# RWKV block with a routed expert layer: first tile ahead of the rest of the setup, expert weights from slot 14 on, last tile combined by quarters

**Trace summary.** How to read it: one execution, slowest core, us unless ns; L and a number is a source line. 1 busy time by engine, 2 the same in 40 slices (tenths; PEclk the granted TensorE clock), 3 DMA queues, 4 the chain that set the end, 5 groups by cost and what they waited for, 6 DMA issues and landing times.

```text
span 898.4 us, 20858 instructions
## 1 busy us (share of the span) xinstructions
PE 746.3 (83%) x6172; PEld 607.1 (68%) x6172; DVE 600.2 (67%) x1782; ACT 432.5 (48%) x1063; POOL 530.1 (59%) x594
## 2 busy tenths in 40 slices
PE   1375776779898999888989999899999999999930
PEld 1144363649686877768777979697869888878830
DVE  2486998889688796977797868797987541212221
ACT  3545665245545465463636455555554453344420
POOL 4175566366464557676645666766556475446773
PEclk9978896979999999998999999999999999999975
DMA  6634435044534437253424354434135564546541
GB/s 180 198 96 140 129 123 193 20 148 133 183 92 132 119 113 200 71 154 95 136 96 125 99 142 85 126 93 122 61 103 142 131 154 111 130 104 145 132 124 41
DMA packets 168638, 110.56 MB, mean 123 GB/s; under 512 B 95939, under 2 KB 140107, under 8 KB 168534
## 3 DMA queue, kind: packets, MB, share of 16 engines
q1 hardware_dynamic: 132694, 76.69, 29.7%
q0 software_dynamic: 8192, 16.79, 7.5%
q10 hardware_dynamic: 27648, 15.74, 6.2%
HBM read 24.22 MB, written 65.01 MB: 99 GB/s over the span
## 4 chain that ended last, share of the span: by engine, by line
PE 55%; DVE 18%; issue 7%; POOL 7%; ACT 5%; ACTq 3%; DMA 3%; SPq 2%; POOLq 0%; DVEq 0%
PE bank L1230 54%; POOL yg L605 4%; ACTq L747 2%; DVE prod L910 2%; DVE y L920 2%; DMA yg<-in_L_ffn_bfc 2%; DVE grs L947 1%; DVE gsq L942 1%; POOL rows L588 1%; ACT ob L754 1%; DVE y L953 1%; DVE gtm L945 1%; DVE y L919 1%; PE bank L1279 1%; DVE state L900 1%
## 5 line engine op out<-in xcount | busy, mean ns | idle before, releaser
L1230 PE MATMUL bank<-wexp,hid 128*128 (+1 forms) x1920 | 261.1, 279 | 1.8 <-ACT yw L732 1.0
L1230 PEld LDWEIGHTS bank<-wexp,hid 128*128 128x128 f32 x1920 | 241.6, 192 | 12.7 <-issue 4.1
L726 ACT ACTIVATE hid<-bank 128x512 f32<-128x512 f32 x240 | 141.7, 594 | 178.5 <-PE bank L1230 151.3
L1230 PE MATMUL bank<-kv,toep 128*128 128x256 f32 x512 | 144.6, 408 | 27.2 <-DVE prod L910 11.4
L1230 PE MATMUL bank<-xX,wexp 128*128 128x128 f16 x2112 | 153.1, 220 | 4.2 <-issue 1.9
L588 POOL DMA_INDIRECT rows<-xhl,slots x128 | 127.4, 996 | 37.0 <-issue 37.0
L605 POOL DMA_INDIRECT yg<-rows,slots x128 | 124.0, 969 | 37.7 <-issue 36.6
L564 POOL TENSOR_TENSOR kv<-rkv 128x512 f32<-128x512 f32 x128 | 137.2, 1088 | 10.2 <-PE bank L1230 10.1
L1230 PEld LDWEIGHTS bank<-xX,wexp 128*128 x2112 | 126.6, 98 | 18.1 <-issue 6.7
L1230 PEld LDWEIGHTS bank<-kv,toep 128*128 128x128 f32 x512 | 92.7, 199 | 45.3 <-issue 25.0
L910 DVE TENSOR_TENSOR prod<-bank,rkv 128x512 f32<-128x512 f32 x128 | 86.9, 679 | 8.3 <-PE bank L1230 8.1
(11 more groups left out here) (184 smaller groups left out, 1106.9 us busy)
## 6 DMA issues: line engine op xcount, KB each, us to landing
rows<-zeros SPq DMA_DIRECT2D x140, 256.0 KB, 3.4
rows<-yw ACTq DMA_DIRECT2D x176, 64.0 KB
shared<-yw ACTq DMA_DIRECT2D x16, 256.0 KB
acc<-shared SPq DMA_DIRECT2D x16, 256.0 KB
out<-ob SPq DMA_DIRECT2D x16, 256.0 KB
xres<-in_L_attn_x SPq DMA_DIRECT2D x7, 512.0 KB, 7.1
xX<-rows SPq DMA_TRANSPOSE x176
yg<-in_L_ffn_Wfc SPq DMA_DIRECT2D x8, 256.0 KB, 2.7
```

The source lines that it names most:

```text
L726: act.activation(hid[:, n % 2, j, :], bkF[j % 2][:, :], ACT.Gelu_apprx_tanh, scale=FC_DESCALE)\
L1230: return pe.matmul(o, lhsT, rhs, start=start, stop=stop, **k)
```

**Old kernel.**

| What | Before |
| --- | --- |
| Median of 3 runs, us | 898.05 (896.23 to 902.44) |
| Profiled execution, us | 900.18 |
| Its span, us | 898.4 |
| Mean granted TensorE clock (share of full) | 0.942 |
| Busy: PE, DVE, ACT, POOL (share of span) | 83%, 67%, 48%, 59% |
| Chain that ended last: PE, DVE, issue, POOL, ACT | 55%, 18%, 7%, 7%, 5% |
| PE busy from 20 to 30 us; from 800 to 820 us | 0.00 us; 19.62 us |
| Bias loads on the chain of waits | 65.18 to 69.82 and 77.07 to 80.73 |
| Addition of a share (`acc<-yg,gk,acc`), mean | 345 ns |

**Task.**

```python
def time_mix(x):                      # x is layernormed
    xx = shift_by_one(x) - x
    r, k, v = ((x + xx * maa) @ W.T for each of r, k, v)
    g = gelu((x + xx * maa_g) @ Wg.T)
    # chunks of a sequence, per head: w = exp(-exp(decay)), u = faaaa
    att = rc @ kc
    yc = att * Wmat @ vc + rc @ state * wb      # Wmat[i, j] = w**(i-j-1) below the diagonal, u on it
    state = ws * state + kc * wk @ vc
    yn = groupnorm(y) * ln_w + ln_b
    return yn * g @ Wo.T

def experts(x):                       # x is layernormed
    shared = gelu_tanh(x @ Wfc_s + bfc_s) @ Wproj_s + bproj_s
    probs = softmax(x @ Wr); topk_p, topk_i = top_k(probs, 2); topk_p /= sum(topk_p)
    routed = sum over the two experts e of topk_p[e] * (gelu_tanh(x @ Wfc[e] + bfc[e]) @ Wproj[e] + bproj[e])
    return shared + routed

x = x + layernorm(time_mix(layernorm(x)))
x = x + layernorm(experts(layernorm(x)))
```

**Modification.** Setup: the copies of the transposed weights come first on ScalarE; the first tile's reciprocal root, mean and normalisation come as soon as their inputs are there; half the exponentials of the decay matrix precede the copy of the high weights and half follow it, and its mask is applied in two halves. The diagonal, the biases, the output weight and the router weight follow behind the first tile's low part; TensorE waits for each of these where it first uses it. The loads of x for batch b are issued at slot 32 b - 16 and the first two expert loads behind the first tile's transposes; the preparation of expert i is at slot 14 + 6 i instead of 4 + 6 i.

Last tile: the reciprocal root and output of tile 14 move behind the last gather; the gathers of tile 15 are in the order of quarters (both shares of a quarter in one part), each quarter with a semaphore, and adding and squaring go quarter by quarter.

```diff
 Z_SQ, Z_GN, Z_YN, Z_YNT, Z_ZT, Z_ZZ, Z_O, Z_OSQ, Z_ORS, Z_X1 = 25, 26, 28, 29, 30, 31, 32, 33, 34, 35
 Z_XST, Z_XRS, Z_XN2, Z_XL2, Z_XT2, Z_LG, Z_ROUTE, Z_RANK, Z_PLACE = 36, 37, 38, 40, 41, 44, 45, 46, 47
 Z_SCAT = 54
-PREP0, PREP_STEP = 4, 6
+PREP0, PREP_STEP = 14, 6
 def put(table, z, what):
...
         put(GATH_AT, z, (u, i))
     for table, z in zip((ACC_AT, COMB_AT, FSQ_AT, FRS_AT, OUT_AT), before):
         put(table, z, u)
+    if u == TILES - 1:
+
+        for table in (FRS_AT, OUT_AT):
+            z = next(z for z in table if u - 1 in table[z])
+            table[z].remove(u - 1)
+            put(table, max(z, gathers[-1] + 1), u - 1)
+        COMB_AT[gathers[-1]], COMB_AT[before[1]] = [u], []
 SLOTS = range(0, max(OUT_AT) + 2)
...
-            "wmix wa_ev late_t late_ev late_lo r_sub br_zero br_n br_hi "
+            "wmix wa_ev wa_low late_ev late_lo r_sub br_zero br_n br_hi "
...
-            "b_fc b_h b_proj y_ev y_st0 y_st1 c_acc0 c_acc1 c_in0 c_in1 c_n f_sq f_ve f_rs f_ob").split()}
+            "b_fc b_h b_proj y_ev y_st0 y_st1 c_acc0 c_acc1 c_in0 c_in1 c_q0 c_q1 c_q2 c_q3 c_n f_sq f_ve f_rs f_ob").split()}
...
                 sp.dma_start(out[b:b + 1, half * TOK:(half + 1) * TOK, :].rearrange("b (k p) c -> p (b k) c", p=P),
                              ob[u % 2][:, :].rearrange("p (k c) -> p k c", c=C)).then_inc(s[f"out_done{u % 2}"], 16)
-            w_load(0)
-            w_load(1)
-            for b in range(1, B):
-                sp.dma_start(xd[:, b, :, :], xv[:, b, :, :]).then_inc(s[f"x_in{b + 1}"], 16)
             for z in SLOTS:
+                if z == Z_XT + 1:
+                    w_load(0)
+                    w_load(1)
+                for b in range(1, B):
+                    if z == 32 * b - 16:
+                        sp.dma_start(xd[:, b, :, :], xv[:, b, :, :]).then_inc(s[f"x_in{b + 1}"], 16)
                 t = tile_at(z, Z_XT)
                 if t is not None:
                     a_xT(t)
...
                 pool.wait_ge(s["const"], 5 + n)
                 pool.memset(onesr[r:r + 1, :], 1.0).then_inc(s["const"], 1)
             pool.wait_ge(s["const"], 7)
-            pool.wait_ge(s["rest_in"], 16 * 2)
-            pool.tensor_tensor(wrt[:, :], wrt[:, :], wrtb[:, :], ALU.subtract).then_inc(s["r_sub"], 1)
             def rsqrt(var, ve, rs, eps, s_in, n_in, s_ve, s_rs, t):
                 pool.wait_ge(s[s_in], n_in)
...
                     if u < 2:
                         pool.wait_ge(s["w_lo"], EXP)
                         pool.wait_ge(s["w_pr"], J * EXP)
-                for i in range(2 * part, 2 * part + 2):
+
+                ends = u == TILES - 1
+                for i in (part, Q + part) if ends else range(2 * part, 2 * part + 2):
                     pool.indirect_dma_start(
                         out=yg[u % 2][:, P * i:P * (i + 1)], out_offset=None, in_=rows_of[g],
                         in_offset=bass.IndirectOffsetOnAxis(
-                            ap=slots[:, 2 * Q * u + i:2 * Q * u + i + 1], axis=0)).then_inc(s[f"c_in{u % 2}"], 16)
-
+                            ap=slots[:, 2 * Q * u + i:2 * Q * u + i + 1], axis=0))\
+                        .then_inc(s[f"c_q{part}" if ends else f"c_in{u % 2}"], 16)
+
+            a_rstd(0)
             for z in SLOTS:
                 t = tile_at(z, Z_RSTD)
-                if t is not None:
+                if t:
                     a_rstd(t)
                 u = tile_at(z, Z_ORS)
                 if u is not None:
...
                     scatter(u, part)
                 for u, part in GATH_AT.get(z, ()):
                     gather(u, part)
-                if z == 1:
-
-                    pool.wait_ge(s["toep_e"], H)
-                    pool.affine_select(out=toep[:, :, :], in_=toep[:, :, :], compare_op=ALU.is_ge, fill=0.0,
-                                       base=-1, pattern=[[0, H], [1, P]], channel_multiplier=-1)\
+                if z in (2, 3):
+
+                    half = slice((z - 2) * HP, (z - 1) * HP)
+                    pool.wait_ge(s["toep_e"], half.stop)
+                    pool.affine_select(out=toep[:, half, :], in_=toep[:, half, :], compare_op=ALU.is_ge, fill=0.0,
+                                       base=-1, pattern=[[0, HP], [1, P]], channel_multiplier=-1)\
                         .then_inc(s["toep_m"], 1)
+                if z == 5:
+                    pool.wait_ge(s["rest_in"], 16 * 2)
+                    pool.tensor_tensor(wrt[:, :], wrt[:, :], wrtb[:, :], ALU.subtract).then_inc(s["r_sub"], 1)
         @block.scalar
...
             def f_sq(u):
                 past(act, "f_ve", u)
                 past_tile(act, "out_done", u - 2, 16)
-                act.wait_ge(s["c_n"], 2 * Q * (u + 1))
-                for q in range(Q):
+                if u < TILES - 1:
+                    act.wait_ge(s["c_n"], 2 * Q * (u + 1))
+                for q in range(Q):
+                    if u == TILES - 1:
+                        act.wait_ge(s["c_n"], 2 * Q * u + 2 * (q + 1))
                     act.activation(ob[u % 2][:, qs(q)], acc[u % 2][:, qs(q)], ACT.Square, scale=C ** -0.5,
                                    accum_out=fss[:, q:q + 1]).then_inc(s["f_sq"], 1)
...
             act.wait_ge(s["params_in"], N_PARAMS)
             act.activation(dexp[:, 0:1], dcol[:, 0:1], ACT.Exp).then_inc(s["set_a"], 1)
+            act.wait_ge(s["setup_t"], 1)
+            copy(pcol[:, :], bkP[:, 0:NB]).then_inc(s["setup_ev"], 1)
+            for i in (V_, R_, K_, G_):
+                act.wait_ge(s["setup_t"], 5)
+                copy(wst[:, i, :], (bkA, bkB, bkC, bkT0)[i][:, 0:C]).then_inc(s["setup_ev"], 1)
             act.wait_ge(s["set_p"], 3)
             copy(lwb[:, :], bkF[0][:, 0:2 * H]).then_inc(s["set_a"], 1)
             act.activation(wl[:, :], bkF[0][:, 2 * H:2 * H + 1], ACT.Exp, scale=-float(P)).then_inc(s["set_a"], 1)
...
             act.wait_ge(s["const"], 4)
             act.activation(wpow[:, :], lwb[:, 0:H], ACT.Exp, scale=pidx[:, 0:1]).then_inc(s["set_a"], 1)
             act.activation(wend[:, :], lwb[:, 0:H], ACT.Exp, scale=pidx[:, 1:2]).then_inc(s["set_a"], 1)
-            for h in range(H):
-                act.activation(toep[:, h, :], ebar, ACT.Exp, scale=lwb[:, h:h + 1]).then_inc(s["toep_e"], 1)
-            act.wait_ge(s["setup_t"], 1)
-            copy(pcol[:, :], bkP[:, 0:NB]).then_inc(s["setup_ev"], 1)
-            for i in range(4):
-                act.wait_ge(s["setup_t"], 2 + i)
-                copy(wst[:, i, :], (bkA, bkB, bkC, bkT0)[i][:, 0:C]).then_inc(s["setup_ev"], 1)
-            act.wait_ge(s["setup_t"], 6)
-            copy(wo_t[:, :], bkT1[:, 0:C]).then_inc(s["setup_ev"], 1)
-            act.wait_ge(s["r_sub"], 1)
-            copy(wrt_hi[:, :], wrt[:, :], W_SCALE).then_inc(s["late_ev"], 1)
+            def decays(heads_of):
+                for h in heads_of:
+                    act.activation(toep[:, h, :], ebar, ACT.Exp, scale=lwb[:, h:h + 1]).then_inc(s["toep_e"], 1)
             b_view = wexp[0:64, :].rearrange("p (e f) -> p e f", f=E_STEP)[:, :, BIAS:BIAS + C]
             for z in SLOTS:
...
                 if t is not None:
                     a_xn(t)
                 if z == Z_XN:
+                    decays(range(HP // 2))
                     act.wait_ge(s["wmix"], 2)
                     copy(wa_hi[:, :, :, :], wm, W_SCALE).then_inc(s["wa_ev"], 1)
+                    decays(range(HP // 2, H))
+                    act.wait_ge(s["setup_t"], 6)
+                    copy(wo_t[:, :], bkT1[:, 0:C]).then_inc(s["setup_ev"], 1)
+                if z == Z_G + 1:
                     act.wait_ge(s["br_n"], 3)
                     copy(b_view, bprow.rearrange("p (e c) -> p e c", c=C), W_SCALE).then_inc(s["br_hi"], 1)
+                    act.wait_ge(s["r_sub"], 1)
+                    copy(wrt_hi[:, :], wrt[:, :], W_SCALE).then_inc(s["late_ev"], 1)
                 t = tile_at(z, Z_EDGE)
                 if t is not None and t % 2:
                     a_edge(t)
...
+            def add_share(u, k, q):
+                a = acc[u % 2][:, qs(q)]
+                dve.scalar_tensor_tensor(out=a, in0=yg[u % 2][:, (Q * k + q) * P:(Q * k + q + 1) * P],
+                                         scalar=gk[:, 2 * Q * u + Q * k + q:2 * Q * u + Q * k + q + 1], in1=a,
+                                         op0=ALU.mult, op1=ALU.add).then_inc(s["c_n"], 1)
+
             def combine(u):
+                past_tile(dve, "c_acc", u, 16)
+                if u == TILES - 1:
+                    for q in range(Q):
+                        dve.wait_ge(s[f"c_q{q}"], 16 * 2)
+                        add_share(u, 0, q)
+                        dve.wait_ge(s["c_n"], 2 * Q * u + 2 * q + 1)
+                        add_share(u, 1, q)
+                    return
                 past_tile(dve, "c_in", u, 16 * 2 * Q)
-                past_tile(dve, "c_acc", u, 16)
                 for k in range(2):
                     for q in range(Q):
```

(67 more changed lines are left out.)

**Estimate beforehand.** The prediction took the head to be bound by waits, not by an engine. Front minus 15 (19 us earlier, less 4 for two preparations) and tail minus 6 gave 898 minus 21, so 877 us, range 867 to 888.

**Outcome.** The kernel now needs 2.5% less time.

The changed kernel takes 877.02 us (median of 4 runs, 873.32 to 883.87) against 897.14 us. The two medians are 20 us apart; the ratio is 0.9754, with a 95% interval of 0.9717 to 0.9791, which is about 22 us less (19 to 25). Of all runs one, of 893.08 us, lies more than 1.5% above the fastest of its kernel (the changed one with the x loads ahead) and is left out of the ratio. The profiled execution took 875.05 us, its span is 873.3 us, 25.1 us shorter than the span of before.

The account below looks back on a forecast made before the run.

Parts of the forecast that it names:

- The first product at 33 us, 19 us earlier: Head: with projection at about 19, VectorE's first product, at 52.25 before, was put at 33, 19 us earlier.
- eight exponentials ahead of the high weights: Head, setup: eight exponentials, then high and low weights, were counted before the first projection at about 19.
- The shift reaches the end: All tiles: every engine runs a fixed order, so the head's 19 us shift should reach the end.
- Two preparations among tiles 2 and 3 cost 4 us: Tiles 2 and 3: bias loads of up to 4.64 us in ScalarE's way, 2 us per preparation, 4 together.
- The end, minus 6 us: Last tile: 3.7 us from earlier gathers, 1.4 from additions, 1.0 from squares; tail minus 6.
- The gathers: Tail: GpSimd issues the last six gathers at 876.93 instead of about 873.2 in the kernel before; 3.7 us.
- the additions: Tail: the last landing stands ahead of two additions (0.35 us each) instead of eight, saving 1.4 us after their waits.
- The squares: Tail: the last landing stands ahead of one square instead of four, saving 1.0 us.
- the output of tile 14 beside the last reciprocal root: Tail: the output of tile 14 was to lie beside the last reciprocal root; no size of its own given.
- The way to slower: Strongest case against: exposed preparations and x loads add 38 us, 898 - 25 + 38 = 911 us; slower was given 0.03.
- Two exposed preparations: Case for slower: successive bias loads lie 12 us apart on the chain, so two exposed preparations could cost 24 us.
- the x loads among the tiles: Case for slower: seven x loads, 14.03 us of SyncE's queue time, now among the tiles, could cost 14 us more.

**Why the prediction of 877 us was right, and which of its steps were off.**

**The main cause.** The kernel runs each engine's instructions in a fixed order, so a gain of the first tile moves the tiles behind it too: with the head alone it was 18.4 us at tile 0 and 16 in the time. I follow `kvm`, VectorE's masked product of keys and values, which each tile has once. With the head of the change alone the kernel took 0.982 of the time before (16 us less), with the end alone 0.993 (6 us less), together 0.975 (22 us less). In the head, the new order of the setup, with the x loads moved among the tiles, brought tile 0's `kvm` 11.1 us forward when the expert preparations stayed at slot 4, and their move to slot 14 another 8.2.

**The first product at 33 us, 19 us earlier: right, with two readings off.** It was worked out by laying the same instructions in the new order. Measured: first projection 18.70 (19 was forecast), first product 33.72, 18.4 us earlier. The forecast counted eight exponentials ahead of the high weights; there are four. That did not show, because the projection waited for the transposed tile (18.70) and not for the weights, whose low part was ready at 17.44. And VectorE's first work on tile 0 in the kernel before was not the product at 52 us but `kvm` at 48.57; it came 19.3 us earlier.

**The shift reaches the end: right in these two profiles, looser in general.** The lead is 19.3 us at tile 0 and 19.5 at the first gather of the last tile, and between 18.9 and 24.1 at the tiles between. That these two agree within 0.2 us is luck: the kernel with the head alone had 18.4 at tile 0 and 13.2 at tile 15, and a kernel that is like the one before up to tile 15 gained 4.4 us between those tiles. By the times the shift is borne out, 16 us less for the head alone with an interval of 11 to 22.

**Two preparations among tiles 2 and 3 cost 4 us: size within the noise, mechanism seen in one profile of four.** The forecast put the cost down to ScalarE's wait for the bias load of each preparation, 2 us each. With the preparations moved in the kernel before and nothing else, `kvm` of tile 0 came 7.7 us earlier and the kernel took 5 us less (2 to 7), so about 3 us of cost, anything from 0 to 5. In that kernel ScalarE's copies behind the last three bias loads waited 0.34 us and twice not at all. Of the cost 2.3 us arise instead on GpSimd and VectorE: two preparation instructions of 1.2 us each stand in a row of back-to-back GpSimd instructions, and a small VectorE instruction is held until the row ends, 7.97 us instead of 5.87. Between tiles 2 and 3, three of four profiles with the preparations from slot 14 have that wait on their chain of waits and no bias load. The fourth, of the changed kernel itself, has a bias load of 2.33 us there, as the forecast had it. (Between tiles 1 and 2 bias loads are on the chain of all four, and of the kernel before.) The rest of the cost is not traced to a line. The page "SBUF — State Buffer" of the Trainium skill, section "Who interferes with whom", says that a VectorE instruction with two SBUF inputs contends with a GpSimd instruction that reads SBUF, that the port pair they share is an exclusive lock, and that the order of issue decides who blocks. The trace agrees that VectorE blocks; the wait here lasted through seven GpSimd instructions in a row, and elsewhere in the same traces through one at a time.

**A mean was forecast, one execution was profiled.** The profiled execution took 875.05 us, 2 us less than the median, and does not have the long wait of VectorE on its chain: TensorE was granted 2.4 GHz from 118 us on, where the kernel with the head alone ran at 1.2 GHz until 124, and VectorE had finished the normalisation before GpSimd's row began. In both TensorE had been nearly idle for 3 us before the lower clock. The page "TensorE: Matmul & The Clock Gate" of the Trainium skill, section "What's actually happening", calls the half rate the resting state that activity lifts; the trace agrees with the two levels and the idle stretch before the lower. Why the clock came back at different times in two nearly equal stretches stays open.

**The end, minus 6 us: right in sum, one term off.** The gathers gave 3.7 us (from the first to the last gather 8.93 us instead of 12.60), the additions 1.45 (2.19 to 0.74). The squares were to give 1.0 and gave 0.33: from the start of the squares to the reciprocal root 1.11 us instead of 1.44. The forecast laid the output of tile 14 beside the last reciprocal root; it stands ahead of it, since the root of tile 15 overwrites what that output reads, and released it 0.6 us after ScalarE was through with the square. Together 5.5; from the first gather of tile 15 to the end 22.0 us instead of 27.6.

**The way to slower.** Two exposed preparations were priced at 24 us and the x loads among the tiles at 14. The preparations cost about 3. The x loads took 0.4 to 1.1 us each to issue among the tiles, and none of them is on the chain of waits of the changed kernel; put back ahead of the slots, they cost the head 5.1 us, since seven issues (9.46 us) then stand before the first tile's transposes.

**What to carry to other kernels.**

In a kernel with a fixed order on every engine, price a change of the head by laying its instructions out up to the first steady instruction of the engine that paces the tiles; that shift is then the gain, less what the moved work does where it lands. Moved work is priced by its neighbours in the new slot, on all engines that it touches: a queue that waits for something else (6.6 us between two tiles, with a bias load behind a group's scatters on the chain) or a row of GpSimd instructions that holds VectorE (2.3 us). Where runs of one kernel differ by 1%, follow one instruction per tile through all profiles; it shows where a difference arises, which the times can't. But one profile is one execution: first see how far two kernels drift apart where their instructions are the same (here 4.4 us), and take the size from the times.

**What the runs showed of the hardware.**

In every profile one small VectorE instruction (0.1 to 0.7 us elsewhere) stayed on record for 5.5 to 8.1 us in the stretch of tile 2 to 3, and ended right after the last of a row of GpSimd instructions with hardly a gap between them: within 0.1 us after it where it takes 0.3 us or less alone, 0.55 us after it in the two profiles where it takes 0.7 alone. It did not get in between two of them.

Elsewhere VectorE did get in. Beside a row of five such GpSimd instructions from 250.09 to 255.22 us in the changed kernel, five small VectorE instructions ran, each ending 0.1 us or less after one of GpSimd's and each on record for 1 us instead of 0.22:

```profile
250.27 0.95 DVE L969 SCALAR_TENSOR_TENSOR grs<-gtm,grs 128x64 f32<-128x64 f32 x1
251.25 0.97 DVE L964 SCALAR_TENSOR_TENSOR gsq<-grs 128x64 f32<-128x64 f32 x1
252.26 0.99 DVE L967 TENSOR_TENSOR gtm<-gsq,gve 128x64 f32<-128x64 f32 x1
```

Which of the two happens is worth several us, and what decides it is not shown. The long waits in the stretch of tile 2 to 3, all but that of the changed kernel, began while GpSimd was still at the scatter ahead of the row (at 127.86 beside a scatter from 127.31 to 128.27 with the head alone); the row at 250.09 began after 3.97 us in which GpSimd was idle.

Seven transfers of 512 KB took 14.03 us to issue on SyncE's queue in the kernel before, behind two sets of expert loads, and 9.46 us in the kernel that issued them first; the time to issue is not fixed.
